# Fill products, a store moved up SP's queue and a new order around the heads in a two-layer gated block

## The chip, the cores and the metric

The kernel runs on one core of a Trainium2 chip. The metric is the device time of one execution in microseconds (us), as the median of several. The profile is of one execution of the same program. TensorE is called PE, VectorE DVE, ScalarE ACT, GpSimd POOL and SyncE SP, as in the profile.

## The reference

The input is x, 16 x 64 tokens of width 256, and a context of the same size. Four blocks follow each other, each added to x with a gate:

```python
x = x + tanh(g_xattn[0]) * L0_xattn(layernorm(x), mask, ctx)   # 32 heads of width 8, rotary, self softmax + gated context softmax
x = x + tanh(g_ffn[0])   * L0_ffn(layernorm(x))                # top-1 of 8 experts, 256 x 256 each
x = x + tanh(g_xattn[1]) * L1_wkv(w, u, layernorm(x), ctx)     # recurrence over the 64 steps
x = x + tanh(g_ffn[1])   * L1_ffn(layernorm(x))                # top-2 of 8 experts, silu(x w1) * (x w3) @ w2, width 704
```

The attention scores of a head are the products of queries and keys plus the mask; a second softmax over the context's keys is scaled by a gate of the head and added. All arithmetic is to fp32 precision; the kernel gets it for some products from two fp32r parts, high and low.

## The kernel before

The 1024 tokens are cut into 8 tiles of 128 rows (two batches of 64 each). A first stage takes the tiles through the first three blocks as a software pipeline. A second stage sorts the rows by expert and runs the fourth block in slots of 128 rows. The change touches the first stage alone.

Each engine has its own instruction stream, written out by hand: `over_tiles` calls `first` for tile 0, then `tile` for tiles 1 to 6 (a hardware loop for 2 to 5), then `last` for tile 7. The order within `tile` is fixed by the order of the calls, and engines meet only at semaphores: `after(eng, s, t, per, n)` waits until semaphore `s` has reached `t * per + n`. In `tile(t)` the attention of tile t runs beside the output projection, the first expert block and the recurrence of tile t-1, and the end of the recurrence of tile t-2. The keys and queries of tile t+1 are prepared at the same time.

The steps that the change and the prediction speak of, with their lines:

- PE. `row_scores` (L1752, L1754) makes scores in the row layout for the maxima; it waits for the spread queries, the high keys `Kh` and the mask `mk`. `attend(t, i)` for i = 0 to 7 makes the transposed scores of one half group in three matmuls: `scores` (L1780, L1781), then `low_and_shift` (L1791), which multiplies by the tile `Q2`. The first `low_and_shift` of a tile waits for `m_row`, which counts four transfers into `Q2`. `values` (L1809) multiplies the exponentials `Pt` by the values; four of them end a tile's attention, with ACT copying each result out (`heads_out`, semaphore `o_in`). `turn_heads` (L1685 into bank_c) transposes the merged heads `ao` of the tile before, `output` (L1828) projects them. `turn_h2` (L1685 into bank_t) transposes the normed rows for the expert block. `constant_products` (L1839) and `fill` (L1817) are matmuls of 512 columns whose results nothing reads. Before the change `fill` is used in tile 7 alone, and `constant_products(bo, 2)` stands in each of the tiles 1 to 6 ahead of `turn_heads`.
- DVE. `heads` (L1107 to L1114) merges the heads of tile t-1 into `ao`, semaphore `ao_in`. `maxima` (L1091) reduces the eight units of row scores; `row_scores` of unit n waits for the maxima of unit n-2. `residual1` (L1119), `ln_stats` and `ln_apply(1)` (L1023) lead from `output` to `turn_h2`, with POOL's `rstd_of` (L498, L500) between them. `mask_low` (L1082) makes the low part of `mk`. `wkv_den` (L1180) and `wkv_num` (L1186) are the scans of the recurrence. `row_stats` (L1006) takes the statistics of a norm. `low_k` (L1077) makes the low keys.
- POOL. `wkv_products` (L355) waits for the exponentials of ACT's `decay`; `wkv_sums` (L363, L368) waits for the scans and for `ao_in` of the heads that DVE merges next. `ctx_of` (L505) copies context rows into `HC`. `low_w0` (L517) makes the low parts of the expert weights, during tile 0.
- SP's queue. In tile 0: the loads, then `high_rows` (L438, two transfers of 512 KB into `Q2`), `shift_rows` (L424, two transfers of 32 KB into `Q2`), then the store of a zeroed block from `ys` (L450), which waits for the semaphore `zr` of a memset on DVE (L1487). The wait is an instruction of the same queue, so what stands behind it waits too.

## Time and profile before

| | us |
|---|---|
| median of 3 runs | 506.09 (505.85 to 508.72) |
| the profiled execution | 506.09 |
| its span in the profile | 503.9 |
| PE busy in the span | 469.6 (93%) |
| DVE busy in the span | 378.2 (75%) |
| ACT busy in the span | 259.5 (51%) |
| POOL busy in the span | 174.1 (35%) |

The profiled execution has the time of the median. 2.2 us of it lie outside the span. The first stage fills the span up to about 284 us, the second the rest.

### The profile page before, as it was taken

The numbers are of one execution on the slowest core, as the hardware profiler recorded it, in microseconds if no ns is written. First come the engines' busy times: TensorE is split into PE (matmuls) and PEld (weight loads), VectorE is DVE, ScalarE is ACT, GpSimd is POOL, SyncE is SP. The second block draws the span as 40 slices with busy tenths as digits, with TensorE's granted clock in tenths as the row PEclk, the third lists the DMA queues.
The fourth block names the chain that finished last, engine by engine and source line by source line (L and its number), as shares of the span: only waits on it lengthen the run. The fifth ranks groups of instructions, "written<-read, shape, count | busy, mean of one in ns | idle before, by whom it ended". The sixth has DMA issues, their size and how long they took to land. (4 is left out here: it accounts for less than half of the span.)

```text
span 503.9 us, 10389 instructions
## 1 busy us (share of the span) xinstructions
PE 469.6 (93%) x3123; PEld 353.8 (70%) x3124; DVE 378.2 (75%) x1007; ACT 259.5 (51%) x562; POOL 174.1 (35%) x228
## 2 busy tenths in 40 slices
PE   4988999999999999999989999999999999999993
PEld 2657868677676686786867765556788788778782
DVE  5785678889998888889877879957776566575640
ACT  2763176374472762845722252425557657666641
POOL 4134012422224124231141061314355566565522
PEclk9987699999999999999999899999999999999997
DMA  7940401304004013040040489648667668668611
GB/s 227 290 85 2 83 7 21 71 21 81 11 23 85 16 31 68 21 83 16 14 84 27 177 312 398 180 135 275 232 167 245 213 203 259 191 220 238 175 22 21
DMA packets 24769, 63.37 MB, mean 126 GB/s; under 512 B 5176, under 2 KB 15296, under 8 KB 21792
## 3 DMA queue, kind: packets, MB, share of 16 engines
q1 hardware_dynamic: 19456, 56.38, 37.0%
q0 software_dynamic: 4416, 6.03, 6.6%
q10 hardware_dynamic: 864, 0.54, 0.3%
q8 instruction: 18, 0.29, 0.2%
q14 instruction: 15, 0.12, 0.1%
HBM read 48.79 MB, written 5.24 MB: 107 GB/s over the span
## 5 line engine op out<-in xcount | busy, mean ns | idle before, releaser
L2019 PE MATMUL bank_o<-w,hT 128*128 (+1 forms) x276 | 68.3, 389 | 2.1 <-issue 1.1
L1406 DVE TENSOR_TENSOR wl<-lw,wh 128x1024 fp32r<-128x1024 f32 (+1 forms) x54 | 60.9, 1129 | 1.1 <-ACT wh L639 1.0
L2019 PEld LDWEIGHTS bank_o<-w,hT 128*128 128x128 f32 (+1 forms) x276 | 48.8, 189 | 16.4 <-issue 11.6
L1091 DVE TENSOR_REDUCE mx<-bank_s 128x8 f32<-128x512 f32 x64 | 42.6, 687 | 16.0 <-PE bank_s L1754 15.8
L639 ACT ACTIVATE wh<-lw 128x1024 fp32r<-128x1024 f32 (+1 forms) x54 | 52.9, 981 | 1.9 <-DMA lw<-in_w 1.9
L498 POOL TENSOR_SCALAR rstd<-mv 128x1 f32<-128x1 f32 x32 | 9.2, 288 | 118.6 <-DVE mv L1011 118.5
L1752 PE MATMUL bank_s<-Kh,Qx 128*128 128x128 f32 x256 | 43.1, 293 | 3.0 <-DVE mk L1082 1.4
L1752 PEld LDWEIGHTS bank_s<-Kh,Qx 128*128 128x128 f32 x256 | 37.8, 200 | 8.0 <-DVE mx L1091 2.9
L593 POOL DMA_INDIRECT out_x<-ys,idx_out x18 | 28.9, 1608 | 35.6 <-ACT ys L911 34.8
L1809 PEld LDWEIGHTS bank_o<-Vx,Pt 128*64 128x64 f32 x1024 | 34.1, 143 | 9.0 <-issue 6.3
L680 ACT ACTIVATE Qx<-qs,CN 128x512 fp32r<-128x512 f32 x56 | 35.8, 713 | 7.1 <-DVE qs L1064 7.0
L1399 DVE TENSOR_TENSOR hh<-sg,bank_s 128x256 f32<-128x256 f32 x46 | 19.0, 418 | 27.2 <-ACT sg L900 25.3
L703 ACT ACTIVATE Pt<-bank_t 128x512 f32<-128x512 f32 x48 | 28.6, 596 | 20.2 <-PE bank_t L1791 19.8
L1809 PE MATMUL bank_o<-Vx,Pt 128*64 128x18 f32 x1024 | 37.2, 216 | 1.5 <-ACT Pt L703 0.8
L1146 DVE SCALAR_TENSOR_TENSOR X<-bank_t,comb,X 128x256 f32<-128x256 f32 (+1 forms) x64 | 30.7, 480 | 3.0 <-PE bank_t L1869 0.9
L911 ACT ACTIVATE ys<-bank_o,tb 128x256 f32<-128x256 f32 x23 | 10.9, 474 | 38.4 <-PE bank_o L2019 36.4
L581 POOL DMA_INDIRECT xg<-normed,idx_in x17 | 24.6, 1444 | 14.2 <-POOL idx_in L578 14.2
L1392 DVE COPY hT<-bank_c 128x256 f32<-128x256 f32 x23 | 9.8, 424 | 25.6 <-PE bank_c L2008 25.6
L900 ACT ACTIVATE sg<-bank_s 128x256 f32<-128x256 f32 x46 | 17.6, 385 | 17.8 <-PE bank_s L1983 12.8
L578 POOL COPY idx_in<-gi 128x1 int32 (+1 forms) x17 | 25.8, 1520 | 0.0
L1999 PE MATMUL bank_s<-wh,xh 128*128 128x512 f32 x72 | 24.2, 417 | 0.0
L1999 PE MATMUL bank_s<-wl,xh 128*128 128x512 f32 x72 | 22.7, 397 | 0.0
(352 smaller groups left out, 1144.9 us busy)
## 6 DMA issues: line engine op xcount, KB each, us to landing
lw<-in_w SPq DMA_DIRECT2D x18, 1408.0 KB
Q<-Qx SPq DMA_DIRECT2D x16, 512.0 KB
up<-in_w SPq DMA_DIRECT2D x5, 1408.0 KB
w<-in_w SPq DMA_DIRECT2D x4, 1536.0 KB
Pt<-in_WT SPq DMA_DIRECT2D x1, 1024.0 KB, 10.8
CT<-in_ctxT SPq DMA_DIRECT2D x1, 896.0 KB, 9.0
X<-in_x SPq DMA_DIRECT2D x1, 768.0 KB, 7.2
out_x<-X SPq DMA_DIRECT2D x6, 128.0 KB, 1.7
```

Of the source, the lines that this page charges most:

```text
L578: pool.tensor_copy(idx_in[par][:, :], gi[:, bass.ts(j - N1, 1)]).then_inc(idx_cp, 1)
L593: pool.indirect_dma_start(rows, bass.IndirectOffsetOnAxis(ap=at_rows, axis=0), ys[par][:, :], None, compute_op=ALU.add).then_inc(added, 16)
L639: return act.activation(dst, src, ACT.Copy, scale=scale)
L680: act.activation(Qx[par][:, :, :, h, :], qs[:, :, :, :].bitcast(F32), ACT.Copy, scale=CN[:, C_HM + h:C_HM + h + 1]).then_inc(qx, 1)
L703: act.activation(Pt[:, g % 2, :, b, :], ((bc, ba)[b] if g == 0 else bt[b])[:, :].rearrange("p (h q) -> p h q", h=HG), ACT.Exp).then_inc(p_ ...
L1091: dve.tensor_reduce(mx[:, :, b, g, :].rearrange("p s n -> p n s"), bs[n % 2][:, :].rearrange("p (n s k) -> p n s k", n=NP, s=2), AX.X, ALU ...
L1146: link(dve.scalar_tensor_tensor(X[:, u, :], bt[n % 2][:, j * HID:(j + 1) * HID], comb[:, e:e + 1], X[:, u, :], ALU.mult, ALU.add))
L1406: dve.tensor_tensor(wl[par][:, :, at:at + k], lw[par][:, :, at:at + k], wh[par][:, :, at:at + k].bitcast(F32), ALU.subtract).then_inc(w_lo, 1)
L1752: pe.matmul(o[:, p * P:(p + 1) * P], Qx[par][:, g, b, 2 * p:2 * p + 2, :], Kh[par][:, b, g, :], start=(p == 0), stop=False)
L1809: ins = pe.matmul(bo[b * S:(b + 1) * S, h * VW:(h + 1) * VW], Pt[:, g % 2, h, b, :], Vx[par][:, g * HG + h, b, :, :].rearrange("p s d -> p ...
L1999: ins = pe.matmul(o, x[:, c, :], w[:, c, cols], start=(i == 0 and c == 0), stop=(i == 2 and c == KT - 1))
L2019: ins = pe.matmul(bo[:, 0:HID], hT[0:k, i, :], w2[0:k, bass.ts(e, 1), i, :].rearrange("p o n -> p (o n)"), start=(i == 0), stop=(i == IT - 1))
```

## The change

It edits the hand-written order of tile 0 and of the tile loop, and leaves the second stage as it is.

- SP: the store of the zeroed block, with its wait on `zr`, moves from behind tile 0's four transfers into `Q2` to ahead of them.
- PE: in tiles 1 to 6 eight fills come in, two after `attend(t, 3)`, two after `attend(t, 7)` and four after `turn_hn`; the two constant products ahead of `turn_heads` go.
- DVE: `mask_low` of the next tile moves up, in tile 0 to right behind `sum_k(1, 1)`; `row_stats(0, t+2)` moves from ahead of `heads` to behind the first of the maxima that follow; the third of the next tile's maxima moves from ahead of `wkv_den` to behind it; `ln_apply(0, t+2)` moves behind `wkv_max`; `wkv_den` waits for all three exponentials.
- POOL: `wkv_sums` no longer waits for `ao_in`; `wkv_products` waits once, for all three exponentials; `ctx_of` stands behind the products and no longer waits for the third norm.
- ACT: `router(t-2)` moves ahead of the second copy of the turned keys.

```diff
--- before.py
+++ after.py
@@ -348,10 +348,9 @@
 
         def wkv_products(eng, u):
 
+            after(eng, dec_exp, u, 3, 3)
             v = CT[:, :, bass.ts(u, P)]
             for i in range(2):
-                after(eng, dec_exp, u, 3, 2 + i)
-                eng.sem_inc(held, 1)
                 eng.tensor_tensor(VE[:, i, 0, :, :].rearrange("p (c b) s -> p c (b s)", c=KT),
                                   VE[:, i, 1, :, :].rearrange("p (c b) s -> p c (b s)", c=KT), v,
                                   ALU.mult).then_inc(ev_in, 1)
@@ -424,6 +423,9 @@
                     sp.dma_start(Q2[S + 2 * hl:S + 2 * hl + 2, :, :].rearrange("s b (k x) -> s (b k) x", x=P).bitcast(F32),
                                  mhl[:, hl, :].bitcast(F32)).then_inc(m_row, 16)
 
+            sp.wait_ge(zr, 1)
+            sp.dma_start(out[B * S:B * S + P, :], ys[0][:, :]).then_inc(z_out, 16)
+
             def store(u, par):
                 after(sp, x3_in, u, 1, 1)
                 sp.dma_start(out_rows[:, u, :], X[:, u, :]).then_inc(x_out, 16)
@@ -444,12 +446,7 @@
                 if prev2:
                     store(t - 2, par)
 
-            def first():
-                tile(0, 0)
-                sp.wait_ge(zr, 1)
-                sp.dma_start(out[B * S:B * S + P, :], ys[0][:, :]).then_inc(z_out, 16)
-
-            over_tiles(sp, first, tile, lambda t, par: tile(t, par, True))
+            over_tiles(sp, lambda: tile(0, 0), tile, lambda t, par: tile(t, par, True))
 
 
 
@@ -549,11 +546,9 @@
                 if prev2:
                     rstd_of(3, t - 2)
                 rstd_of(2, t - 1)
+                wkv_products(pool, t - 1)
                 if nxt2:
-                    after(pool, ln_done[2], t - 1, 1, 1)
                     ctx_of(t + 2)
-                wkv_products(pool, t - 1)
-                after(pool, ao_in, t, 1, 1)
                 wkv_sums(pool, t - 1)
 
             def last(t, par):
@@ -812,9 +807,9 @@
                 exps(t, 3)
                 evac_kT(t + 1, 1 - par, range(1))
                 exps(t, 4)
-                evac_kT(t + 1, 1 - par, range(1, BT))
                 if prev2:
                     router(t - 2)
+                evac_kT(t + 1, 1 - par, range(1, BT))
                 if not (isinstance(t, int) and t == 0):
                     evac_kk(t - 1)
                 exps(t, 5)
@@ -1174,7 +1169,7 @@
                 ins.then_inc(arg_in, 1)
 
             def wkv_den(u):
-                after(dve, dec_exp, u, 3, 2)
+                after(dve, dec_exp, u, 3, 3)
                 for i in range(KT * BT):
                     c, b = i // BT, i % BT
                     dve.tensor_tensor_scan(PQ[:, 1, i, 1:S + 1], EX[:, 0, c, b * S:(b + 1) * S], VE[:, 0, 1, i, :], 0.0, ALU.mult, ALU.add)
@@ -1461,18 +1456,19 @@
 
             def keys_and_norm(t, par, nxt2):
                 low_k(t + 1, 1 - par, 0)
-                if nxt2:
-                    ln_apply(0, t + 2)
-                mask_low(t + 1, 1 - par)
                 low_k(t + 1, 1 - par, 1)
                 if not (isinstance(t, int) and t == 0):
                     wkv_max(t - 1)
+                if nxt2:
+                    ln_apply(0, t + 2)
                 if not (isinstance(t, int) and t == 0):
                     wkv_diff(t - 1)
                     wkv_clamps(t - 1)
-                maxima(t + 1, range(3))
+                maxima(t + 1, range(2))
                 if not (isinstance(t, int) and t == 0):
                     wkv_den(t - 1)
+                maxima(t + 1, range(2, 3))
+                if not (isinstance(t, int) and t == 0):
                     wkv_num(t - 1)
 
             def first():
@@ -1492,16 +1488,18 @@
                 sum_k(1, 0)
                 rope_k(1, 1)
                 sum_k(1, 1)
+                mask_low(1, 1)
                 dve.wait_ge(prep_act, 2)
                 keys_and_norm(0, 0, True)
                 constants_of()
 
             def tile(t, par, prev2, nxt2):
                 u, w = t - 1, t - 2
+                heads(u)
+                maxima(t, range(3, 4))
                 if nxt2:
                     row_stats(0, t + 2)
-                heads(u)
-                maxima(t, range(3, 6))
+                maxima(t, range(4, 6))
                 if nxt2:
                     row_norm(0, t + 2)
                 residual1(u)
@@ -1532,8 +1530,9 @@
                 if prev2:
                     after(dve, h4_out, w - 1, 16, 32)
                     ln_apply(3, w, par)
+                sum_k(t + 1, 0)
                 row_stats(2, u)
-                sum_k(t + 1, 0)
+                mask_low(t + 1, 1 - par)
                 row_norm(2, u)
                 rope_k(t + 1, 1)
                 sum_k(t + 1, 1)
@@ -2047,6 +2046,8 @@
             def second_half(t, par, prev2, nxt2):
                 prev = not (isinstance(t, int) and t == 0)
                 attend(t, par, 3, prev, True)
+                if prev:
+                    fill(t + 1, 2)
                 if prev2:
                     turn_h4(t - 2, par)
                 values(t, par, 0, prev)
@@ -2064,10 +2065,14 @@
                 values(t, par, 2, prev)
                 row_scores(t + 1, 1 - par, range(1, 2))
                 attend(t, par, 7, prev, True)
+                if prev:
+                    fill(t + 1, 2)
                 row_scores(t + 1, 1 - par, range(2, 3))
                 values(t, par, 3, prev)
                 if nxt2:
                     turn_hn(t + 2)
+                if prev:
+                    fill(t + 1, 4)
                 row_scores(t + 1, 1 - par, range(3, 4))
                 if nxt2:
                     project_q(t + 2)
@@ -2090,8 +2095,6 @@
 
             def tile(t, par, prev2, nxt2):
                 row_scores(t, par, range(4, 5))
-                after(pe, o_in, t - 1, G, G)
-                constant_products(bo, 2)
                 turn_heads(t - 1, True)
                 row_scores(t, par, range(5, 6))
                 output(t - 1)
```

SP's queue in tile 0, first of the kernel before, then of the changed one. `zr`, `qx`, `m_hi` and `m_lo` are semaphores.

```order
L413 DMA wg<-in_wgateT 128x2x8
L438 DMA Q<-Qx 64x4x512 [waits qx,filled]
L438 DMA Q<-Qx 64x4x512
L424 DMA Q<-mhl 2x32x128 [waits m_hi]
L424 DMA Q<-mhl 2x32x128 [waits m_lo]
L450 DMA out_x<-ys 128x256 [waits zr]
```

```order
L412 DMA wg<-in_wgateT 128x2x8
L427 DMA out_x<-ys 128x256 [waits zr,filled]
L440 DMA Q<-Qx 64x4x512 [waits qx]
L440 DMA Q<-Qx 64x4x512
L423 DMA Q<-mhl 2x32x128 [waits m_hi]
L423 DMA Q<-mhl 2x32x128 [waits m_lo]
```

The store and its wait for `zr` now stand ahead of all four transfers into `Q2`.

PE from the end of tile 1, right after its last `values`, to `turn_heads` in tile 2 (the rows L343 and L337 are branches and register work), before and after.

```order
L1685 MATMUL bank_a<-CN,hn 128x128 x2
L1752 MATMUL bank_s<-Kh,Qx 128x128 x4
L1754 MATMUL bank_s<-mk,Idup 128x4x64
L1697 MATMUL bank_b<-wq,HS 128x256 x2
L343 UNCONDITIONAL_BRANCH
L343 ISA
L1752 MATMUL bank_s<-Kh,Qx 128x128 x4
L1754 MATMUL bank_s<-mk,Idup 128x4x64
L337 ISA
L1839 MATMUL bank_o<-w0h,Idup 128x512 x2
L337 ISA
L1685 MATMUL bank_c<-CN,ao 128x128 x2
```

```order
L1684 MATMUL bank_a<-CN,hn 128x128 x2
L1816 MATMUL bank_b<-w0h,Idup 128x512 x4
L1751 MATMUL bank_s<-Kh,Qx 128x128 x4
L1753 MATMUL bank_s<-mk,Idup 128x4x64
L1696 MATMUL bank_b<-wq,HS 128x256 x2
L343 UNCONDITIONAL_BRANCH
L343 ISA
L1751 MATMUL bank_s<-Kh,Qx 128x128 x4
L1753 MATMUL bank_s<-mk,Idup 128x4x64
L337 ISA
L1684 MATMUL bank_c<-CN,ao 128x128 x2
```

Four fills (L1816) came in behind the turned norm rows, and the two constant products (L1839) ahead of the turned heads are gone.

DVE at the same place, from the last clamp of the recurrence to the heads: `mx` are maxima, `PQ` the scans, `st` the row statistics.

```order
L1173 TENSOR_SCALAR AR<-dd,nuc 128x128
L1091 TENSOR_REDUCE mx<-bank_s 128x4x2 x3
L1180 SCALAR_TENSOR_TENSOR PQ<-EX,VE 128x64 x4
L1186 SCALAR_TENSOR_TENSOR PQ<-EX,VE 128x64 x4
L343 UNCONDITIONAL_BRANCH
L1006 ISA
L1006 BN_STATS st<-X 128x6
L337 ISA
L1107 RECIPROCAL rec<-Oc 128x64
```

```order
L1168 TENSOR_SCALAR AR<-dd,nuc 128x128
L1086 TENSOR_REDUCE mx<-bank_s 128x4x2 x2
L1175 SCALAR_TENSOR_TENSOR PQ<-EX,VE 128x64 x4
L1086 TENSOR_REDUCE mx<-bank_s 128x4x2
L1181 SCALAR_TENSOR_TENSOR PQ<-EX,VE 128x64 x4
L343 UNCONDITIONAL_BRANCH
L343 ISA
L1102 RECIPROCAL rec<-Oc 128x64
```

The third of the maxima now stands between the two scans, and no row statistics stand ahead of the reciprocal that opens the heads.

POOL in tile 1, from the reciprocal root of the third norm to the sums of the recurrence, before and after.

```order
L500 TENSOR_TENSOR rstd<-rstd,mhalf 128x1 [waits ln2_eps]
L505 COPY HC<-CT 128x2x64 [waits kv_mm,ln2_done]
L505 COPY HC<-CT 128x2x64
L355 TENSOR_TENSOR VE<-VE,CT 128x256 [waits dec_exp] x2
L363 TENSOR_TENSOR ND<-PQ,EX 128x256 [waits wkv_step,ao_in]
L363 TENSOR_TENSOR ND<-PQ,EX 128x256
L368 TENSOR_TENSOR ND<-ND,VE 128x256 [waits nd_mul,ev_in]
```

```order
L497 TENSOR_TENSOR rstd<-rstd,mhalf 128x1 [waits ln2_eps]
L354 TENSOR_TENSOR VE<-VE,CT 128x256 [waits dec_exp]
L354 TENSOR_TENSOR VE<-VE,CT 128x256
L502 COPY HC<-CT 128x2x64 [waits kv_mm]
L502 COPY HC<-CT 128x2x64
L362 TENSOR_TENSOR ND<-PQ,EX 128x256 [waits wkv_step]
L362 TENSOR_TENSOR ND<-PQ,EX 128x256
```

The sums (L363, L362 after the change) have lost their wait on `ao_in`, and the context copies moved between products and sums.

## Rows read from the trace of the kernel before

**Rows 1.** The page: granted TensorE clock, 40 slices of 12.6 us.

```profile
PEclk9987699999999999999999899999999999999997
```

**Rows 2.** Busy time in stretches of tile 0; clock behind POOL.

```profile
34.50:37.50 3.00, 3.00 (x9) 2.33 (x8) 2.90 (x8) 2.98 (x6) 0.00 (x0) 0.50 0.03 5
...
45.00:48.00 3.00, 3.00 (x28) 2.25 (x29) 0.71 (x2) 0.60 (x1) 0.00 (x0) 0.50 0.03 5
...
54.80:58.20 3.40, 3.40 (x14) 3.04 (x14) 2.38 (x6) 1.04 (x3) 0.00 (x0) 0.50 0.97 175
```

**Rows 3.** Timeline of SP's queue: start, length, line, transfer.

```profile
29.95 1.22 SPq L424 DMA_DIRECT2D Q<-mhl  x2
32.84 0.38 SPq L450 DMA_DIRECT2D out_x<-ys  x1
51.46 1.32 SPq L438 DMA_DIRECT2D Q<-Qx  x2
```

**Rows 4.** DMA from 50 to 60 us, 40 slices, busy tenths.

```profile
DMA  0000000000098999999989999979899898500000
```

**Rows 5.** Timeline of PE in tile 0: start, length, line, idle before.

```profile
34.90 0.63 PE L1791 MATMUL bank_c<-Q,Kl 128*128 128x512 f32 x1
...
42.52 0.39 PE L1791 MATMUL bank_t<-Q,Kl 128*128 128x512 f32 x1
44.35 0.95 PE L1752 MATMUL bank_s<-Kh,Qx 128*128 128x128 f32 x4 [1.44 <-DVE mk L1082]
...
58.87 0.38 PE L1685 MATMUL bank_c<-CN,ao 128*128 128x128 f32 x2
```

**Rows 6.** Timeline of PE, from the end of tile 2 into tile 4.

```profile
120.92 0.44 PE L1685 MATMUL bank_a<-CN,hn 128*128 128x128 f32 x2
...
123.36 0.62 PE L1839 MATMUL bank_o<-w0h,Idup 128*128 128x512 f32 x2
124.28 0.44 PE L1685 MATMUL bank_c<-CN,ao 128*128 128x128 f32 x2 [0.29 <-DVE ao L1114]
...
129.75 0.44 PE L1685 MATMUL bank_t<-CN,h 128*128 128x128 f32 x2 [0.33 <-DVE h L1023]
...
148.61 0.56 PE L1752 MATMUL bank_s<-Kh,Qx 128*128 128x128 f32 x4
...
152.76 0.33 PE L1754 MATMUL bank_s<-mk,Idup 128*128 128x256 f32 x1
153.29 1.11 PE L1809 MATMUL bank_o<-Vx,Pt 128*64 128x18 f32 x32 [0.20 <-ACT Pt L703]
154.34 0.44 PE L1685 MATMUL bank_a<-CN,hn 128*128 128x128 f32 x2
...
156.78 0.63 PE L1839 MATMUL bank_o<-w0h,Idup 128*128 128x512 f32 x2
```

**Rows 7.** Timeline of PE in the last tile: three and six fills.

```profile
255.40 0.86 PE L1817 MATMUL bank_b<-w0h,Idup 128*128 128x512 f32 x3
...
260.45 1.56 PE L1817 MATMUL bank_b<-w0h,Idup 128*128 128x512 f32 x6
```

**Rows 8.** DVE: all masks (ns least/median/most); timeline, ends of tiles 2, 3.

```profile
L1082 DVE TENSOR_TENSOR mk<-MK,mk x8: 288/289/2332, 19.7 to 246.7; 64x128 fp32r<-64x128 f32 x8
...
121.89 0.39 DVE L1006 BATCH_NORM_STATS2 st<-X 128x6 f32 x1
...
153.13 0.69 DVE L1091 TENSOR_REDUCE mx<-bank_s 128x8 f32<-128x512 f32 x1 [0.56 <-PE bank_s L1754]
```

**Rows 9.** Timeline of POOL; scans of L1180 from 296 to 305 us.

```profile
41.74 2.41 POOL L517 TENSOR_TENSOR w0l<-VE,w0h 128x1024 fp32r<-128x1024 f32 x1
...
124.30 1.32 POOL L363 TENSOR_TENSOR ND<-PQ,EX 128x256 f32<-128x256 f32 x2 [3.76 <-DVE ao L1114]
...
297.37 0.74 POOL L524 TENSOR_TENSOR h2l<-h2T,h2h 128x256 fp32r<-128x256 f32 x1 [0.54 <-ACT h2h L639]
...
L1180 DVE TENSOR_TENSOR_SCAN PQ<-EX,VE x4: 258/258/691, 297.6 to 298.6; 128x64 f32<-128x64 f32 x4
```

## Prediction

> **What bounds the kernel now.** The edits lie in the first stage, so I read only the part up to about 284 us. First the clock line of the page [rows 1]: apart from slices 3 to 5 (roughly 25 to 63 us) and one drop near 287 us the granted clock is above 0.9. So the tile loop already runs at 2.4 GHz, and products that nothing reads can earn nothing there by keeping the clock up. Only tile 0 has a clock to win back: in 34.5 to 37.5 us and again from 45 to 58.2 us it is 0.50, which is 1.2 GHz [rows 2].
>
> Then PE's timeline of a whole tile [rows 6]. One tile takes 154.34 - 120.92 = 33.42 us. Its waits are short: 0.29 us for the merged heads, 0.33 us for the normed rows of the expert block, 0.20 us for the last exponentials [rows 6], and two or three more of this size. PE is the bound, and DVE, the next fullest, is close behind. So each microsecond of new PE work costs a microsecond unless it lands in one of these waits. A wait costs a little more than its idle time, since the end of the row before is modelled; I count from start to start.
>
> Last, SP's queue and PE in tile 0 [rows 3, 5]: the first product that needs Q2 starts at 34.90 us, and there is one wait of 1.44 us for the mask, 42.9 to 44.35 us.
>
> **The fills.** Three of them take 0.86 us and six take 1.56 us, so one is 0.70 / 3 = 0.233 us [rows 7]. The change adds eight to a tile, 1.87 us, and removes two constant products, 0.47 us.
>
> - Four fills behind the turned norm rows. From that row to the turned heads it is now 124.28 - 120.92 = 3.36 us, of which 0.47 are the constants and 124.28 - 123.36 - 0.47 = 0.45 the wait for the heads [rows 6]. After: 3.36 - 0.47 - 0.45 + 0.93 = 3.37 us. The fills stand in for both, and nothing is lost up to here, as long as DVE has the heads by then.
> - DVE gets them sooner. The statistics of 0.39 us no longer stand ahead of the heads, and the scan fills the 0.56 us in which DVE waited for PE's third unit [rows 8]. The heads can end some 0.7 us ahead of PE, which shortens the chain heads, output, first residual, norm, turned normed rows, where PE waits 0.33 us now. The store of time there is at most that wait, 0.45 us from start to start. I take -0.2 us; the bounds are -0.45 and, if the heads are slowed by POOL (below), +0.7.
> - Two fills behind the fourth attention step: PE does not wait there, and the turned norm of the next block is just in time. +0.47 us.
> - Two fills behind the eighth step: the wait for the exponentials, 153.29 - (152.76 + 0.17) = 0.36 us [rows 6], takes most of them. +0.11 us.
>
> That is 0.58 us for each of six tiles, +3.5 us, and -0.2 us for the five tiles that begin behind fills and have the whole chain, -1.0 us. In the last tile the four fills go into its wait for the heads. The loop comes to +2.5 us, with bounds of 6 x 0.58 - 5 x 0.45 = +1.2 and 3.5 + 3.5 = +7.
>
> **POOL's sums.** They waited 3.76 us for the heads [rows 9] and now start with the scans' end, which is when DVE starts the heads. Two rows say that the engines get in each other's way: of eight mask operations of DVE the median takes 0.29 us and the longest 2.33 us [rows 8]; it is the one for which PE waits in tile 0 until 44.35 us, and POOL's operation of 2.41 us from 41.74 us runs beside it [rows 5, 9]; and of four scans one takes 0.69 us, the others 0.26, beside a POOL operation of 0.74 us [rows 9]. The heads have four operations with two inputs in SBUF. One collision costs 0 to 0.43 us by the scans, so the heads may grow by 0 to 1.7 us against some 0.7 us of slack. I take 0.7, that is no delay of PE, and keep +1.0 us a tile as the upper end. The Trainium skill (GPSIMD Engine Reference, section 8, key points) states that GpSimd shares its SBUF interfaces with VectorE and contends with instructions that have two SBUF inputs; that speaks against dropping this wait, and these rows agree.
>
> **SP's store.** This is the edit with a large price. Before, the last transfers into Q2 went out at 29.95 to 31.17 us, ahead of 34.90 us, and the large ones earlier still. The store goes out at 32.84 us, as the memset on DVE allows, and takes 0.38 us [rows 3]. Now everything for Q2 stands behind it and starts at 33.22 us. How long it needs is shown by tile 1: issued at 51.46 us, the engines are busy from 52.75 to about 58.8 us, 7.4 us from issue to the end [rows 3, 4]. So 33.22 + 7.4 = 40.6 us, and about 0.4 us for the small ones queued behind: the first product with Q2 starts at 41.0 instead of 34.90 us. **+6.1 us** (5.7 to 6.8). Nothing hides it: everything on PE after this product is behind it, and the other engines wait for PE.
>
> **The mask and the clock in tile 0.** The mask now stands ahead of POOL's long operations, and PE arrives 6 us later anyway: -1.44 us [rows 5]. What the clock does decides more. From the row scores at 44.35 us to the turned heads at 58.87 us it is 14.52 us, nearly all at half clock [rows 2, 5]; the same work in tile 3 at full clock is 156.78 - 148.61 = 8.17 us up to the constants [rows 6], with 0.3 us of waiting for the heads 8.5. The drop that begins before 34.9 us is over soon behind 37.5 us, after PE did long products; the second begins behind the mask's gap. The 6 us gap should bring a drop too, so that PE resumes at 0.50. If the clock returns after some 3.5 us, as it did then after 3, and stays, since the mask's gap is gone, I get +0.3 us for the longer start and 8.5 - 14.5 = -6.0 us.
>
> Tile 0: 6.1 + 0.3 - 1.4 - 6.0 = -1.0 us. The moves on ACT and of the context copies are off every path: 0.
>
> **Sum.** -1.0 + 2.5 = +1.5 us on the profiled execution of 506.09 us, which equals the median: **507.6 us**.
>
> The Trainium skill (TensorE: Matmul & The Clock Gate, part 1) has the clock gated by default and released by activity. By it the clock would be back soon after PE resumes, which is the forecast. The trace agrees behind 37.5 us and not behind 45 us, where PE is busy 3.00 of 3.00 us and 3.40 of 3.40 us and the clock stays at 0.50 [rows 2].
>
> **Rivals.**
>
> 1. The clock does not come back before the end of tile 0. For: from 45 to 58.2 us PE was full with short products (values, row scores) and got no clock [rows 2], and after the long products come just these. Against: 2.9 us of long products come first. Price: the saving of 6.0 us is lost, and the 5 us that now run at full clock (38 to 42.9, the end of the row at 42.52) take about 3 more [rows 5]. 507.6 + 9 = 516.5 us. It decides from the moment at which the long products end, near 44 us. A clock that returns halfway gives 510 to 512.
> 2. POOL's sums slow the heads by more than the slack: +1.0 us in each of six tiles, 513.6; half of it, 510.5.
> 3. The other engines catch up so far that all of PE's short waits vanish: the loop's fills cost +1.2 us or less, and the first row scores profit too: 503 to 505.5 us. Under 501 would need the transfers into Q2 to take 3 us less than in tile 1.
> 4. The fills do not fill: their wait on the low queries could hold PE. Against: the query projection behind them waits on nothing later either, and the low queries are made before the experts' sums, early in the tile.
>
> **Chances.** Forecast (505.5 to 509) 0.45; rival 1 0.22, its halfway form 0.13; rival 2 0.08; rival 3 0.12. A measurement of this kernel tells about 1% from no change, that is 501.0 and 511.2 us. Slower: rival 1, and parts of its halfway form and of rival 2: 0.33. Faster: 0.06. Within 1%: 0.61. The range leaves out a tenth on either side: 503.5 to 516.5.
>
> **What the changed profile would show.** The first Q2 product near 41 us with a wait of about 6 us on a DMA before it, and the store issued ahead of both large transfers. No wait on the mask. The clock at 0.50 from there to about 44.5 us, and then 1.00 (forecast) or 0.50 to the first query projection (rival 1). A tile period of 33.8 us instead of 33.42. No wait of PE for the heads (else rival 2, and the heads' operations longer than 0.43 us with POOL's sums beside them). I am wrong if Q2 is filled faster than in tile 1, or if the tile period moves by more than 1 us.

## The result, and the profile after

The changed kernel takes 525.68 us (median of four, 523.75 to 527.79) against 506.35 us before (505.85 to 508.72): ratio 1.037, 95% interval 1.032 to 1.042. It is slower by 19.3 us. The prediction was 507.6 us with a range to 516.5, so it was wrong. The profiled execution took 526.25 us with a span of 524.1 us, 20.2 us more than the span before. Medians here and below are of all timed executions, while ratios leave out those over 1.5% above the fastest of their kernel, so a ratio need not be the quotient of two medians.

Where the 20.2 us lie is read from one row of each kernel: all transposes of the merged heads by PE, with the start of the first (end of tile 0) and of the last (tile 6 turned in tile 7), before and after:

```profile
L1685 PE MATMUL bank_c<-CN,ao x14: 272/273/330, 58.9 to 257.3; 128*128 128x128 f32 x14
L1684 PE MATMUL bank_c<-CN,ao x14: 272/298/332, 62.7 to 277.1; 128*128 128x128 f32 x14
```

Tile 0 ends 62.7 - 58.9 = 3.8 us later. From there to the last heads it is 214.4 instead of 198.4 us, 16.0 us more; I call this stretch, six tile periods long, the loop. Behind it 247.0 instead of 246.6 us are left. So four fifths of the net loss are in the loop. In tile 0 a larger loss and a gain cancel for the most part, as a_store_back below shows.

**Tile 0.** SP's queue and PE (timelines; start, length), to be held against [rows 3, 5]:

```profile
32.05 0.37 SPq L427 DMA_DIRECT2D out_x<-ys  x1
32.45 1.30 SPq L440 DMA_DIRECT2D Q<-Qx  x2
33.80 4.60 SPq L423 DMA_DIRECT2D Q<-mhl  x2
...
33.56 0.40 PE L1780 MATMUL bank_a<-Idup,mk 128*128 128x512 f32 x1
43.78 0.76 PE L1790 MATMUL bank_c<-Q,Kl 128*128 128x512 f32 x1 [9.82 <-issue]
...
62.69 0.44 PE L1684 MATMUL bank_c<-CN,ao 128*128 128x128 f32 x2
```

The store leads and the first product with Q2 starts at 43.78 instead of 34.90 us, after 9.82 us without work. ("issue" as the releaser means that the profile shows none; it is the wait on the four transfers.) The two small transfers take 4.60 us to issue; before it was 1.22 us [rows 3]. The DMA engines, 30 to 46 us in 40 slices of 0.4 us, show why:

```profile
DMA  0000000626899999999999971001111000000100
```

They are full until about 39.6 us: the large transfers need 7.1 us from issue to end, about as in tile 1, where it was 7.3 [rows 3, 4]. Behind them come some short bursts to about 42.4 us, which I take to be the small ones.

The granted clock in stretches (columns as in [rows 2]: PE busy, weights, DVE, ACT, POOL, clock, DMA):

```profile
34.00:38.00 4.00, 0.00 (x0) 0.00 (x0) 3.87 (x11) 1.76 (x3) 0.00 (x0) 0.71 0.97 178
43.80:52.40 8.60, 8.60 (x51) 6.67 (x51) 0.68 (x1) 3.66 (x7) 0.00 (x0) 0.50 0.01 2
52.60:56.00 3.40, 3.40 (x51) 2.84 (x51) 1.70 (x3) 1.47 (x4) 0.00 (x0) 0.98 0.01 2
```

It falls during the stall, PE resumes at 1.2 GHz, and near 52.7 us, 9 us later, 2.4 GHz is back. The mask costs nothing any more: all eight take 0.29 us, where one took 2.33 [rows 8].

```profile
L1077 DVE TENSOR_TENSOR mk<-MK,mk x8: 289/290/290, 19.1 to 260.9; 64x128 fp32r<-64x128 f32 x8
```

**The loop.** The end of tile 2 on PE (with the turned heads of the next tile as the last row), DVE and POOL:

```profile
127.84 0.44 PE L1684 MATMUL bank_a<-CN,hn 128*128 128x128 f32 x2
128.03 1.19 PE L1816 MATMUL bank_b<-w0h,Idup 128*128 128x512 f32 x4
...
132.64 0.44 PE L1684 MATMUL bank_c<-CN,ao 128*128 128x128 f32 x2 [1.42 <-DVE ao L1109]
...
134.58 1.21 PE L1751 MATMUL bank_s<-Kh,Qx 128*128 128x128 f32 x4
...
169.31 0.43 PE L1684 MATMUL bank_c<-CN,ao 128*128 128x128 f32 x2 [1.52 <-DVE ao L1109]
...
125.89 1.95 DVE L1175 TENSOR_TENSOR_SCAN PQ<-EX,VE 128x64 f32<-128x64 f32 x4
127.76 0.66 DVE L1086 TENSOR_REDUCE mx<-bank_s 128x8 f32<-128x512 f32 x1
128.34 0.82 DVE L1181 TENSOR_TENSOR_SCAN PQ<-EX,VE 128x64 f32<-128x64 f32 x4
129.08 0.53 DVE L1102 RECIPROCAL rec<-Oc 128x64 f32<-128x64 f32 x1
129.64 0.34 DVE L1103 TENSOR_TENSOR rec<-rec,thg 128x32 f32<-128x32 f32 x1
130.01 1.71 DVE L1105 TENSOR_TENSOR On<-Oc,rec 128x256 f32<-128x256 f32 x2
131.76 0.83 DVE L1109 TENSOR_TENSOR ao<-On 128x256 f32<-128x256 f32 x1
...
126.04 1.42 POOL L354 TENSOR_TENSOR VE<-VE,CT 128x256 f32<-128x256 f32 x2 [7.70 <-ACT VE L757]
...
129.24 1.33 POOL L362 TENSOR_TENSOR ND<-PQ,EX 128x256 f32<-128x256 f32 x2 [1.32 <-DVE PQ L1181]
130.53 1.77 POOL L367 TENSOR_TENSOR ND<-ND,VE 128x256 f32<-128x256 f32 x2
```

PE reaches the turned heads and waits 1.42 us where it waited 0.29 [rows 6]. The likely reason stands in the DVE rows, and the experiments below test it. The heads' operations with two inputs in SBUF are about twice as long while POOL's sums (L362, L367) run. The same rows of the kernel before, while POOL waits:

```profile
120.32 0.91 DVE L1180 TENSOR_TENSOR_SCAN PQ<-EX,VE 128x64 f32<-128x64 f32 x4
...
122.77 0.19 DVE L1108 TENSOR_TENSOR rec<-rec,thg 128x32 f32<-128x32 f32 x1
123.00 0.76 DVE L1110 TENSOR_TENSOR On<-Oc,rec 128x256 f32<-128x256 f32 x2
123.80 0.43 DVE L1114 TENSOR_TENSOR ao<-On 128x256 f32<-128x256 f32 x1
```

The scans of the denominator (L1175, L1180 before) have grown too, from 0.91 to 1.95 us, beside POOL's products (L354). Before, these ran at 119.13 us beside maxima, which read PSUM. The reciprocal (L1102), with one input, keeps its 0.53 us.

And the clock, which never fell between 60 and 284 us before, falls behind three of the six waits, near 134, 206 and 278 us:

```profile
134.60:138.00 3.40, 3.40 (x14) 2.80 (x13) 2.78 (x8) 0.00 (x0) 1.13 (x4) 0.51 0.00 0
```

The row scores at 134.58 take 1.21 us for what takes 0.74 at full clock. 3.4 us at half clock cost about 1.7 us, so the two drops inside the loop cost an estimated 3.4 us. The third lies behind the last turned heads, where the kernel before has a drop of the same length, from 287 to 290 us.

### The profile page after: what moved, and what is told of

Read it like the earlier page. It is cut to its first block and busy times, and to the rows that moved or that the text cites. A ratio compares the mean times of both kernels' runs of the same rounds, so it can differ in the third digit from the quotient of the medians.

```text
span 524.1 us, 10435 instructions
## 1 busy us (share of the span) xinstructions
PE 475.7 (91%) x3159; PEld 359.9 (69%) x3160; DVE 391.4 (75%) x1007; ACT 260.1 (50%) x562; POOL 174.9 (33%) x228
## 5 line engine op out<-in xcount | busy, mean ns | idle before, releaser
L495 POOL TENSOR_SCALAR rstd<-mv 128x1 f32<-128x1 f32 x32 | 7.7, 239 | 145.4 <-DVE mv L1006 145.4
L573 POOL COPY idx_in<-gi 128x1 int32 (+1 forms) x17 | 27.0, 1587 | 0.0
L354 POOL TENSOR_TENSOR VE<-VE,CT 128x256 f32<-128x256 f32 x14 | 10.1, 741 | 47.2 <-ACT VE L757 47.2
## 6 DMA issues: line engine op xcount, KB each, us to landing
Pt<-in_WT SPq DMA_DIRECT2D x1, 1024.0 KB, 11.1
```

The source lines that it names most:

```text
L573: pool.tensor_copy(idx_in[par][:, :], gi[:, bass.ts(j - N1, 1)]).then_inc(idx_cp, 1)
```

## The experiments

Theory: three separate causes, POOL's sums beside the heads (most), the late Q2, the fills. Rivals: the fills are what costs, or the new order of DVE. The names with b_ are the kernel before with one part of the change, those with a_ the changed kernel with a part undone, those with c_ the kernel before with the harmless parts. One table for all; "heads" are the starts of the first and last turned heads in the profiled execution, as above, "loop" their difference, and the ratio is against the kernel before on the same chip.

| kernel | median us | ratio (95%) | heads | loop |
|---|---|---|---|---|
| before | 506.35 | 1 | 58.9, 257.3 | 198.4 |
| after | 525.68 | 1.037 (1.032 to 1.042) | 62.7, 277.1 | 214.4 |
| b_pool | 517.19 | 1.025 (1.018 to 1.031) | 51.7, 261.5 | 209.8 |
| b_fills | 509.49 | 1.007 (1.004 to 1.011) | 55.1, 259.1 | 204.0 |
| b_store | 509.43 | 1.007 (1.004 to 1.009) | 62.4, 261.3 | 198.9 |
| b_store_mid | 501.75 | 0.993 (0.990 to 0.996) | 54.4, 253.3 | 198.9 |
| b_store_warm | 506.42 | 1.005 (1.001 to 1.010) | 57.9, 256.8 | 198.9 |
| b_mask | 498.45 | 0.986 (0.981 to 0.991) | 51.0, 249.9 | 198.9 |
| a_pool_wait | 514.37 | 1.019 (1.015 to 1.023) | 60.1, 263.4 | 203.3 |
| a_pool_mx | 513.90 | 1.013 (1.010 to 1.017) | 60.7, 264.1 | 203.4 |
| a_no_fills | 526.54 | 1.044 (1.033 to 1.055) | 62.3, 279.7 | 217.4 |
| a_store_back | 514.53 | 1.023 (1.013 to 1.033) | 50.1, 265.9 | 215.8 |
| a_repaired | 500.34 | 0.992 (0.988 to 0.995) | 50.9, 251.3 | 200.4 |
| a_rep_mx | 497.63 | 0.985 (0.981 to 0.989) | 50.7, 249.9 | 199.2 |
| c_heads | 497.13 | 0.989 (0.980 to 0.999) | 49.7, 246.9 | 197.2 |
| c_heads_first | 497.65 | 0.982 (0.979 to 0.985) | 54.9, 252.5 | 197.6 |

The first turned heads scatter between kernels that are the same up to there (51.0 in b_mask, 54.9 in c_heads_first): the clock in tile 0 differs from execution to execution. So a cause in the loop is read from the loop's column, which the clock of tile 0 does not touch, and the medians confirm it. Drops of the clock inside the loop do count in it.

### POOL's sums

**b_pool**

```diff
-                after(pool, ao_in, t, 1, 1)
                 wkv_sums(pool, t - 1)
```

> The kernel before with POOL's edit alone: the sums of the recurrence no longer wait for the merged heads. Theory: they run beside the heads' four operations, which grow from 0.19, 0.76 and 0.43 us to about 0.34, 1.7 and 0.8 us; DVE gives the heads 1.4 us later and PE waits 1.4 us or more for them in each of six tiles (partly covered by the 0.29 us it waits already): 512 to 515 us, and the clock may fall after such a wait. Rival (slack takes it, as the prediction had it): 506 to 507.5 us.

Measured: 517.19 us and a loop of 209.8 us, +11.4. The theory's mechanism holds and its price is higher. DVE's timeline at the end of a tile, PE's waits for the heads (us in all, times, longest), and the clock behind one of them:

```profile
118.40 0.64 DVE L1107 TENSOR_TENSOR rec<-rec,thg 128x32 f32<-128x32 f32 x1
119.08 1.76 DVE L1109 TENSOR_TENSOR On<-Oc,rec 128x256 f32<-128x256 f32 x2
120.87 0.42 DVE L1113 TENSOR_TENSOR ao<-On 128x256 f32<-128x256 f32 x1
```

```profile
PE bank_c L1684 <- DVE ao L1113: 10.8, 6, 2.4
```

```profile
86.00:90.00 4.00, 4.00 (x19) 3.64 (x19) 2.27 (x7) 0.17 (x1) 0.00 (x0) 0.57 0.00 0
```

The waits were 2.1 us in five tiles before, so 8.7 us are new, and behind three of the six waits the clock drops. The rest of the 11.4 us fits these drops: two of 3.4 us lie inside the loop (from 86 and from 158 us), an estimated 3.4 us together. This profiled execution had no drop in tile 0, its time is 510.8 us; the others took 516 us and more.

**a_pool_wait** puts that one line back into the changed kernel.

> The changed kernel with the wait of POOL's sums for the merged heads put back. Theory: the heads' operations are back at 0.42 us, PE's wait of 1.4 us for them goes, and 9 to 11 us of the 19.4 go with it: 515 to 517 us. The scans of L1176 stay at 0.49 us each, since the products beside them are not touched. Rival (the order of DVE and the fills cost the time, and POOL's sums only fill a gap): 522 us or more.

Measured: 514.37 us, loop 203.3, 11.1 us less. PE's wait for the heads falls from 8.9 us to one of 0.2 us, and the loop has no drop of the clock. The two experiments agree: POOL's sums cost 11 of the 16 us in the loop.

### The scans

**a_pool_mx** has POOL's wait as well, and the third maxima ahead of the scans:

```diff
-                maxima(t + 1, range(2))
+                maxima(t + 1, range(3))
                 if not (isinstance(t, int) and t == 0):
                     wkv_den(t - 1)
-                maxima(t + 1, range(2, 3))
-                if not (isinstance(t, int) and t == 0):
                     wkv_num(t - 1)
```

> The changed kernel with POOL's wait put back and the third of the next tile's maxima ahead of the scans again, so that POOL's products run beside the maxima, which read PSUM. Theory: the scans fall from 0.49 to 0.27 us each, DVE is 0.9 us sooner, and another 1 to 3 us go beyond what POOL's wait alone gives back: 512 to 515 us. Rival (DVE has slack there, or the third maxima is worth its place between the scans): the same time as with POOL's wait alone, or 1 us more.

Measured: the scans are back, as these rows of a_pool_wait and a_pool_mx show (busy, mean ns), but the loop is 203.4 us as without the edit. The rival holds: with fills in front of the turned heads PE arrives no sooner.

```profile
L1176 DVE TENSOR_TENSOR_SCAN PQ<-EX,VE 128x64 f32<-128x64 f32 x24 | 11.5, 539 | 0.0
```

```profile
L1176 DVE TENSOR_TENSOR_SCAN PQ<-EX,VE 128x64 f32<-128x64 f32 x24 | 5.5, 287 | 0.0
```

### The fills

**b_fills** is the kernel before with the eight fills in and the constant products out.

> The kernel before with PE's edit alone: eight fills a tile in, two constant products out. Theory: 0.58 us a tile as the prediction has it, 3.5 us in all, 509.8 us; the wait of PE for the heads appears nowhere over 0.3 us. Rival (the fills are what costs): PE is the bound and nothing hides them, 8 x 0.233 - 0.47 = 1.4 us a tile for six tiles and more where the other engines fall out of step: 514.5 us or more.

Measured: 509.49 us. The total is as expected, but by luck: the loop took 204.0 us, +5.6, or 0.93 a tile and not 0.58, while tile 0, which this edit does not touch, was quicker in this profiled execution (55.1 instead of 58.9 us) and, by their clocks, in others too. PE in one tile:

```profile
153.07 0.44 PE L1685 MATMUL bank_a<-CN,hn 128*128 128x128 f32 x2
...
156.69 0.43 PE L1685 MATMUL bank_c<-CN,ao 128*128 128x128 f32 x2 [0.26 <-DVE ao L1114]
```

From the turned norm, with the four fills behind it, to the turned heads it is 3.62 us instead of 3.36 [rows 6], +0.26, and the wait for the heads is still there. That leaves 0.67 us a tile for the other four fills.

**a_no_fills** takes the fills out of the changed kernel and puts the constant products back.

> The changed kernel without the eight fills, the two constant products ahead of the turned heads put back. Theory (the parts add up): the fills cost 0.9 us a tile beside the kernel before (34.36 instead of 33.44 us from heads to heads), so that 5 of the 19.4 us go: 520 us. With the heads late from POOL, a part of the four fills ahead of them stands in a wait of PE anyway, so it may be 3 us only: 522 us. Rival (the fills hide most of POOL's delay and keep the clock up in the loop): no gain, 525 us or more, with more drops of the clock.

Measured: 526.54 us, 0.9 us above the changed kernel, with spreads that overlap. The rival holds here: taking the fills out gains nothing. The profiled execution was the longest of the four, 530.71 us, so its loop of 217.4 us, 3.0 us more than with the fills, is at the upper end. In it PE's waits for the heads grow from 8.9 to 12.3 us:

```profile
PE bank_c L1684 <- DVE ao L1109: 12.3, 6, 2.6
```

and the clock falls behind all six waits instead of three:

```profile
PEclk9985999899898897998998999999999999999998
```

Inside the loop it is at half for 23.8 us instead of 6.8, an estimated 8.5 us of time, while the loop is only 3.0 us longer. So by this estimate the fills take some 5.5 us of PE here too, as in b_fills, and give at least that much back by keeping the clock up. With POOL's wait in place the loop is 203.3 us with the fills (a_pool_wait) and 200.4 us with neither fills nor constants (a_repaired): 2.9 us. The price of the fills is set by what stands around them: 5.6 us beside the kernel before, 2.9 us with the new order, nothing in front of late heads.

### The store and the clock of tile 0

**b_store** is the kernel before with SP's edit alone.

> The kernel before with one edit: the store of the zeroed block stands ahead of the four transfers into Q2. Theory (three separate causes: late Q2 in tile 0, POOL beside DVE's two-input operations, the fills): this alone makes the stall that the changed kernel shows, the first product with Q2 near 43.8 instead of 34.9 us, with the small transfers taking some 4.6 us to issue instead of 1.2; the mask's wait is hidden behind it, and tile 0 ends about 3.8 us later as in the changed kernel: 510 us (508 to 512). Rival (the stall is one of the whole edit, for example of the other order of POOL and DVE in tile 0): first product near 41 us and 505 to 508 us, or no cost at all.

Measured: 509.43 us, the first product with Q2 at 43.18 us, the first turned heads at 62.4. The theory holds:

```profile
31.60 0.37 SPq L428 DMA_DIRECT2D out_x<-ys  x1
32.01 1.30 SPq L441 DMA_DIRECT2D Q<-Qx  x2
33.35 4.70 SPq L424 DMA_DIRECT2D Q<-mhl  x2
```

**b_store_mid** sends the large transfers, then the store, then the small ones:

```diff
                 high_rows(t, par)
+                if isinstance(t, int) and t == 0:
+                    sp.wait_ge(zr, 1)
+                    sp.dma_start(out[B * S:B * S + P, :], ys[0][:, :]).then_inc(z_out, 16)
                 shift_rows(t)
...
             def first():
                 tile(0, 0)
-                sp.wait_ge(zr, 1)
-                sp.dma_start(out[B * S:B * S + P, :], ys[0][:, :]).then_inc(z_out, 16)
```

> The kernel before with the store of the zeroed block between the two large transfers into Q2 and the two small ones. Theory: what costs 9 us is that the large transfers start late and the small ones are queued while these run; with the large ones sent at 21 us as before, the small ones take 1.2 us to issue behind the store, from about 32.5, and the first product with Q2 starts near 36.5 instead of 34.9 us: the stall is 2 to 3 us, and the clock decides whether 506 or 509 us follow. Rival (any store to memory ahead of the small ones slows their issue): 4.6 us of issue again, and a first product near 40 us.

Measured: 501.75 us. The issue is as the theory has it and the first product with Q2 starts at 37.94 us, 1.4 us later than expected; the time is lower than either expected.

```profile
32.80 0.37 SPq L445 DMA_DIRECT2D out_x<-ys  x1
33.21 1.22 SPq L424 DMA_DIRECT2D Q<-mhl  x2
...
37.94 0.77 PE L1792 MATMUL bank_c<-Q,Kl 128*128 128x512 f32 x1 [3.18 <-issue]
```

Small transfers alone issue in 1.22 us and the product follows 4.7 us behind their start; behind the large ones it was 10.0 us (33.80 to 43.78). With 3 us of delay the kernel is 4 us faster than before: PE no longer waits for the mask, and the clock, back 2.8 us after PE resumed, stays up to the end of tile 0.

**b_store_warm** is b_store with products in the stall:

```diff
+                table_products(bo, 19)
                 for b in range(BT):
                     low_and_shift(0, 0, 0, b)
```

> The kernel before with the store ahead of the transfers into Q2, and 19 table products that nothing reads in the stall that this makes (19 x 0.47 = 8.9 us by the 1.89 us that four such products take at 18.3 us). Theory (the stall costs its 9 us, and the half clock behind it comes on top of that): the clock stays at 1.00, Q2 comes at 43 us as in the kernel with the store alone, the rest of tile 0 takes some 17 us as in the kernel with the mask early, and the first turned heads come at 60 instead of 62.4 us: 507 us. Rival (the clock falls in spite of the products, for what comes behind): 62.4 us and 509.5 us.

Measured: 506.42 us (b_store 509.43), no drop of the clock, and from the first product with Q2 to the turned heads 57.9 - 42.7 = 15.2 us instead of 62.4 - 43.2 = 19.2.

```profile
33.45 8.36 PE L1842 MATMUL bank_o<-CN 128*128 128x256 f32 x38
42.72 0.47 PE L1789 MATMUL bank_c<-Q,Kl 128*128 128x512 f32 x1 [0.91 <-issue]
```

So 4 us of b_store are the clock's. The late Q2 has a price of 57.9 - 51.0 = 6.9 us against b_mask, which has neither a stall nor a drop.

**b_mask** is the kernel before with one line moved, in tile 0 alone:

```diff
-                mask_low(t + 1, 1 - par)
+                if not (isinstance(t, int) and t == 0):
+                    mask_low(t + 1, 1 - par)
...
                 sum_k(1, 1)
+                mask_low(1, 1)
                 dve.wait_ge(prep_act, 2)
```

> The kernel before with the mask of tile 1 made earlier in tile 0 alone, ahead of POOL's long operations. Theory: PE's wait of 1.44 us in tile 0 goes and the clock, which stays at 0.50 behind it from 45 to 58 us, stays high: 1.4 + 5.9 = 7 us, 499 us. Rival: the clock falls there for the work done, not for the gap: 1.4 us alone, 505 us.

Measured: 498.45 us, as the theory has it. The wait for the mask is gone, and the page's clock line has nothing below 9 up to the last slice:

```profile
PEclk9999999999999999999999999999999999999998
```

So the rival, that the clock falls for the work done, is out: the work is the same. But the wait does not take the clock with it every time. In b_pool's profile, which keeps the old mask, it is longer and the clock stays at full speed behind it:

```profile
43.00 0.66 PE L1751 MATMUL bank_s<-Kh,Qx 128*128 128x128 f32 x4 [1.82 <-DVE mk L1081]
```

```profile
44.00:58.00 14.00, 13.18 (x127) 10.06 (x126) 10.66 (x31) 3.77 (x11) 1.92 (x5) 1.00 0.41 76
```

Three of the 53 executions of the kernel before that were timed beside these runs took 498.0 to 499.1 us, the time of b_mask. And an early mask does not rule a drop out: c_heads_first has it and was at 0.50 from 35 to 45 us. So the moved mask removes a wait behind which the clock fell in most executions, and what decides it in the others stays open.

**a_store_back** puts the store back behind the transfers, in the changed kernel.

> The changed kernel with the store of the zeroed block behind the transfers into Q2 again. Theory: Q2 is there at 35 us, the mask is early, and tile 0 is that of the kernel before without its gap: the first turned heads at 51 to 55 us instead of 62.7, 514 to 518 us. Rival (the stall was paid for by the clock that came back): 522 us or more.

Measured: 514.53 us, the first turned heads at 50.1: 12.6 us sooner than in the changed kernel, while the loop is 1.4 us longer, with one more drop of the clock in it. The theory holds. By the medians the store costs 11.2 us in the changed kernel, as much as POOL's sums (11.3). Tile 0 shows only +3.8 us of it, since the rest of the change makes tile 0 end at 50.1 instead of 58.9 us, 8.8 us sooner, the same gain as b_mask's.

### What is left of the change

**a_repaired** undoes all three: the store behind, POOL's wait back, no fills.

> The changed kernel with the three costly parts undone: the store behind, POOL's sums behind the heads, no fills (no constant products either). What stays of the change: the order of DVE, of the context copies and of ACT, POOL's products behind all three exponentials. Theory: as fast as the kernel before with the mask early and the heads first, 496 to 500 us. Rival (what stays has a cost of its own, the scans that run at half speed beside POOL's products above all): 501 to 505 us.

Measured: 500.34 us, loop 200.4, between the two; 2 us of the loop's 16 are left. PE's waits for the heads, and the scans:

```profile
PE bank_c L1687 <- DVE ao L1112: 5.7, 6, 1.1
```

```profile
L1178 DVE TENSOR_TENSOR_SCAN PQ<-EX,VE 128x64 f32<-128x64 f32 x24 | 11.5, 539 | 0.0
```

**a_rep_mx** has the third maxima ahead of the scans too.

> The changed kernel with the store behind, POOL's sums behind the heads and no fills, and with the third of the next tile's maxima ahead of the scans again. Theory: the scans of the denominator take 0.28 us instead of 0.54 us, the heads end about 1 us sooner, PE's 5.7 us of waiting for them in six tiles go down to 1 to 2 us, and the loop takes 198 instead of 200.4 us from the first turned heads to the last: 497 to 498 us. Rival (the scans have slack, and the other moves cost the time): 500.3 us as without this edit.

Measured: 497.63 us, loop 199.2; 1.2 of the 2 us are the scans'. They came down to 343 ns and not to 280, and PE still waits 4.7 us in all, so the edit did half of what was expected in the loop. The total met the theory all the same, in part by luck: the two profiled executions differ by 1.9 us, of which the loop has 1.2.

```profile
PE bank_c L1685 <- DVE ao L1112: 4.7, 6, 1.1
```

```profile
L1178 DVE TENSOR_TENSOR_SCAN PQ<-EX,VE 128x64 f32<-128x64 f32 x24 | 6.8, 343 | 0.0
```

**c_heads_first** and **c_heads** build on b_mask. Both move the row statistics behind the heads (the part shown); the first also drops the constant products.

```diff
-                if nxt2:
-                    row_stats(0, t + 2)
                 heads(u)
-                maxima(t, range(3, 6))
+                maxima(t, range(3, 4))
+                if nxt2:
+                    row_stats(0, t + 2)
+                maxima(t, range(4, 6))
```

> The kernel before with three edits that the theory holds to be good or harmless: the mask of tile 1 early in tile 0, the row statistics behind the heads, and no constant products ahead of the turned heads (no fills, POOL's wait kept, the store behind). Theory: 498.4 us for the mask alone, and the heads end 0.39 us sooner, so that PE gains 0.3 to 0.5 us in each of six tiles: 495 to 497 us. Rival: PE then waits the 0.47 us of the constant products for the heads instead, and the statistics, now later, delay the norm of tile t+2: 498 to 500 us.

> The kernel before with the mask early in tile 0 and the row statistics behind the heads, the constant products kept. Theory: the constant products stand in a wait of PE for the heads, so with or without them the time is within 1 us of 497.6 us. Rival: with the heads sooner they are pure cost, 0.47 us in six tiles, and this kernel is back at 499 to 501 us.

Measured: 497.65 and 497.13 us, loops of 197.6 and 197.2. Heads 0.39 us sooner bring 1.3 to 1.7 us in the loop against b_mask (198.9), less than the 0.3 to 0.5 a tile expected, and the constant products cost nothing. These two, a_rep_mx and b_mask lie within 1.3 us of each other, which their spread doesn't tell apart; all four beat both given kernels, and nearly all of the gain is the one moved mask. The moves on ACT, of the context copies and of the other norms were not undone one by one; a_rep_mx, which has them, has a loop 1.6 us longer than c_heads_first, which has not.

## Why the prediction was wrong

**POOL's sums: the step that failed.** The prediction took 0.7 us for the collision, "that is no delay of PE", and kept +1.0 us a tile as the upper end. Measured: the four operations grow by 0.15 + 0.95 + 0.40 = 1.5 us, near the 1.7 us that it had as the bound. PE waits 8.9 us for the heads instead of 2.1, and the clock falls behind three of the waits, two of them in the loop. Together 11.1 us (a_pool_wait) where the sum had 0. Its own sign of being wrong, a wait for the heads and longer operations beside POOL's sums, came in every tile. Three things were wrong in one step. The value was taken in the middle of the bounds although the collision is certain once POOL's start is tied to the scans' end: every one of the six tiles has it. The slack of 0.7 us was not there: 1.5 us of growth came out as 1.48 us of wait a tile, and a_repaired, without the fills' 0.93 us, waits 0.95 us a tile, so that with the fills the heads would come just in time. And no clock was priced in, though rows 2 and 5 had shown the clock falling behind a wait of 1.44 us. Rival 2 (513.6 us, chance 0.08) was this mechanism at half its size.

**The scans** were not looked at as victims. The order notes that the third maxima moves behind `wkv_den`; that this puts POOL's products beside the scans, 0.91 to 1.95 us, was not in the prediction. By itself it is worth 1.2 us of the loop without fills and nothing with them.

**The fills.** +0.58 us a tile for four of them; b_fills shows 0.67. The other four were said to stand in for the constants and the wait, at 0; they cost 0.26 beside the kernel before, where PE still waited for the heads behind them. The gain of 0.2 a tile from sooner heads is about right: c_heads has 1.7 us in six tiles. With POOL's wait back the loop is +4.9 us (a_pool_wait) against a forecast of +2.5: too low by 2.4 us, inside the bounds of +1.2 to +7. The opening sentence, that products nobody reads can earn nothing in the loop by keeping the clock up, held for the kernel before, whose waits are short; in front of late heads they did keep it up (a_no_fills).

**The late Q2.** Forecast 41.0 us (+6.1), measured 43.78 (+8.9), beyond the bound of 6.8. The large transfers took 7.1 us, near the 7.4 us read from tile 1, and went out 0.8 us sooner than forecast. What was mis-sized is the "0.4 us for the small ones queued behind": their issue took 4.60 us, and the product started 4.2 us after the engines were done with the large ones. With the large transfers on time and only the small ones late (b_store_mid) the product came 3.0 us later than before instead of 8.9.

**The mask**: its wait went, as predicted, by 1.44 us.

**The clock in tile 0.** The clock was to return "after some 3.5 us"; in the changed kernel it took 9, so from the first product with Q2 to the turned heads it was 18.9 us, not the forecast 16.9. That is part of the way to rival 1. That the clock would come back was right, and b_mask, which ends tile 0 7.9 us sooner, fits the reading that the mask's gap had cost it, though in b_pool a longer gap did not. Tile 0 altogether: +3.8 instead of -1.0, of which 2.8 by Q2 and 2.0 by the clock. The rough cancelling in tile 0 was right in kind: -8.8 us by the mask and the clock without the store, +12.6 by the store with the clock that it costs.

**The sum**, by the profiled executions: tile 0 missed by 4.8 us, POOL by 11.1, the rest of the loop by 2.4, and 0.4 lie behind it, 18.7 us for 526.25 - 507.6 = 18.7. The term that missed by most was one that the prediction wrote as zero.

The Trainium skill (GPSIMD Engine Reference, section 8, key points) has VectorE's instructions with two SBUF inputs contend with GpSimd. The rows of b_pool agree: 0.76 us become 1.76 for the two such operations of L1109. Here the rule pointed the right way and the prediction gave it too little weight.

## What to carry to other kernels

A wait that keeps one engine off a stretch is worth what the other engine's operations there would lose: read the length of the same operation with and without the neighbour, multiply by all of them, and only then subtract slack. Before a transfer is moved past others in a queue, ask what is in flight when the last small one is issued, for the consumer waits for that one. Filler products can be judged only with the wait that they stand in: here the same eight cost 5.6 us, 2.9 us or nothing.

## What the runs showed of the hardware

- DVE operations of 128 x 256 with two SBUF inputs took 0.42 us alone and 0.83 to 0.91 us beside POOL's tensor operations; scans of 64 steps 0.28 and 0.54 us (means over the loop). Of POOL's own operations beside them two took 1.77 instead of 1.42 us (L367); the two of L362 kept their 1.3 us. Operations reading PSUM (maxima, 0.69 us) and the reciprocal with one input (0.53 us) kept their length.
- The issue of two 32 KB transfers took 1.22 us with free DMA engines and 4.60 to 4.70 us right behind two of 512 KB.
- Waits of PE of 1.42 to 1.64 us in the loop were followed by a stretch at 1.2 GHz in three of six tiles (after), waits of 1.39 to 2.41 us also in three of six (b_pool), waits of 1.89 to 2.63 us in six of six (a_no_fills), and waits of up to 1.14 us in none (before, a_repaired). Behind stalls of 9.8 and 9.7 us the clock came back some 9 us after PE resumed (after, b_store), behind the stall of 3.2 us it took 2.8 us (b_store_mid). What makes it sooner or later was not settled.
